# Graph attention: one exponential per head and tile, with the leaky line ahead of it

## The diff under test

A unit now lies in one buffer of five and is worked on in place. For heads 0 to 2, DVE forms max(a_dst, 0.2 a_dst - 0.8 a_src) from a kept fifth of a_dst; with a_src added in the exponential's bias that is the leaky score. For head 3, ScalarE forms relu(-0.8 a_dst - 0.8 a_src) and GpSimd adds a_dst to it, which is the same value. One exponential follows, in place, and DVE's product with the tile of C, in place too. Four messages and sums are kept instead of two, two tiles of C instead of three, and DVE works two units ahead with the leaky line.

```diff
--- before.py
+++ after.py
@@ -827,7 +827,7 @@
         now = sb("gat_best_now", [P, 2, HEADS])
         best_all = sb("gat_best_all", [P, 4])
         bias_up = sb("gat_bias_up", [P, NT * HEADS])
-        bias_down = sb("gat_bias_down", [P, NT * HEADS])
+        src_part = sb("gat_src_part", [P, NT * HEADS])
         params, turned, copied, used, ready, back = (sig[k] for k in ("params", "turned", "out", "used", "to_act", "from_act"))
         with nc.Block() as block:
             @block.sync
@@ -962,7 +962,7 @@
                 link(dve.tensor_tensor(best_all[:, 3:4], best_all[:, 1:2], best_all[:, 2:3], ALU.max))
 
                 link(dve.tensor_scalar(bias_up[:, :], a_src[:, :], best_all[:, 3:4], None, ALU.subtract))
-                link(dve.tensor_scalar(bias_down[:, :], a_src[:, :], 0.2, best_all[:, 3:4], ALU.mult, ALU.subtract))
+                link(dve.tensor_scalar(src_part[:, :], a_src[:, :], -0.8, None, ALU.mult))
                 link.done()
 
             @block.gpsimd
@@ -973,13 +973,22 @@
         pooled.passed(1)
 
 
-        R = 3
+        R = 2
         REAL = N_NODES + 1
         TAIL = 64
-        down = (xt, st["norm_work"])
-        with (nc.sbuf_tensor("gat_exp", [P, 2, NP], FP32) as expd,
-              nc.sbuf_tensor("gat_share", [P, 2, NP], FP32) as share, nc.sbuf_tensor("gat_den", [P, 2, 2], FP32) as den,
-              nc.sbuf_tensor("gat_message", [P, 2, HD], FP32) as message, nc.sbuf_tensor("extremes_blank", [P, 2 * FEAT], FP32) as blank):
+        LAST = HEADS - 1
+        UNITS = NT * HEADS
+        KEEP = 4
+        with (nc.sbuf_tensor("gat_fifth", [P, LAST, NP], FP32) as fifth, nc.sbuf_tensor("gat_slot", [P, NP], FP32) as slot_more,
+              nc.sbuf_tensor("gat_den", [P, KEEP, 2], FP32) as den,
+              nc.sbuf_tensor("gat_message", [P, KEEP, HD], FP32) as message, nc.sbuf_tensor("extremes_blank", [P, 2 * FEAT], FP32) as blank):
+            work = (xt, out, st["norm_work"], st["ring"][:, R, :], slot_more)
+            SLOTS = len(work)
+            lifted, bent, pool_lifted, fifths = (signal(nc, st, "gat_" + name) for name in ("lifted", "bent", "pool_lifted", "fifths"))
+
+            def cell(n, width):
+                return work[n % SLOTS][:, 0:width]
+
             ring = st["ring"]
             exped, shared, scaled, spent, joined, inverted = sig["from_act"], sig["shared"], sig["scaled"], sig["used"], sig["dve"], sig["to_act"]
             with nc.Block() as block:
@@ -992,7 +1001,7 @@
                     for t in range(R):
                         load(t, t, 0)
 
-                    sp.wait_ge(joined.sem, joined.at(4))
+                    sp.wait_ge(joined.sem, joined.at(SLOTS + 2))
                     sp.dma_start(st["extremes"][EP - TAIL * P:EP, :].rearrange("(c p) w -> p c w", p=P),
                                  blank[:, :].unsqueeze(1).to_broadcast((P, TAIL, 2 * FEAT))).then_inc(params.sem, 16)
                     for t in range(R, NT):
@@ -1001,58 +1010,77 @@
 
                 @block.scalar
                 def _(act):
-                    def scale_message(t, n, par):
+                    def scale_message(n):
                         act.wait_ge(inverted.sem, inverted.at(n + 1))
-                        act.activation(message[:, par, :], dyn_tile(wh, t, HD), ACT.Copy, scale=den[:, par, 1:2]).then_inc(scaled.sem, 1)
-
-                    def exps(t, slot, turn):
-                        for h in range(HEADS):
-                            n = t * HEADS + h
-                            if not isinstance(n, int) or n >= 2:
-                                act.wait_ge(shared.sem, shared.at(n - 1))
-                            act.activation(expd[:, h % 2, 0:N_NODES], a_dst[:, h, 0:N_NODES], ACT.Exp, bias=bias_up[:, bass.ds(n, 1)])
-                            act.activation(down[h % 2][:, 0:N_NODES], a_dst[:, h, 0:N_NODES], ACT.Exp, bias=bias_down[:, bass.ds(n, 1)],
-                                           scale=0.2).then_inc(exped.sem, 1)
-                            if not isinstance(n, int) or n >= 1:
-                                if not isinstance(n, int) or n >= 3:
-                                    act.wait_ge(spent.sem, spent.at(n - 2))
-                                scale_message(t if h else t - 1, n - 1, 1 - h % 2)
-                    unrolled(act, R, exps)
-                    last_head = NT * HEADS - 1
-                    scale_message(NT - 1, last_head, last_head % 2)
+                        if n >= KEEP:
+                            act.wait_ge(spent.sem, spent.at(n - KEEP + 1))
+                        act.activation(message[:, n % KEEP, :], dyn_tile(wh, n // HEADS, HD), ACT.Copy, scale=den[:, n % KEEP, 1:2]).then_inc(scaled.sem, 1)
+
+                    def bend(n):
+                        if n >= SLOTS:
+                            act.wait_ge(spent.sem, spent.at(n - SLOTS + 1))
+                        act.activation(cell(n, N_NODES), a_dst[:, LAST, 0:N_NODES], ACT.Relu, bias=src_part[:, n:n + 1], scale=-0.8).then_inc(bent.sem, 1)
+
+                    for h in range(LAST):
+                        act.activation(fifth[:, h, 0:N_NODES], a_dst[:, h, 0:N_NODES], ACT.Copy, scale=0.2).then_inc(fifths.sem, 1)
+                    for n in range(UNITS):
+                        t, h = divmod(n, HEADS)
+                        if h == LAST:
+                            act.wait_ge(pool_lifted.sem, pool_lifted.at(t + 1))
+                        else:
+                            act.wait_ge(lifted.sem, lifted.at(t * LAST + h + 1))
+                        act.activation(cell(n, N_NODES), cell(n, N_NODES), ACT.Exp, bias=bias_up[:, n:n + 1]).then_inc(exped.sem, 1)
+                        if n >= 1:
+                            scale_message(n - 1)
+                        if h == 0:
+                            bend(n + LAST)
+                    scale_message(UNITS - 1)
+
+                @block.gpsimd
+                def _(pool):
+                    for t in range(NT):
+                        n = t * HEADS + LAST
+                        pool.wait_ge(bent.sem, bent.at(t + 1))
+                        pool.tensor_tensor(cell(n, N_NODES), cell(n, N_NODES), a_dst[:, LAST, 0:N_NODES], ALU.add).then_inc(pool_lifted.sem, 1)
 
                 @block.vector
                 def _(dve):
 
-                    dve.memset(share[:, :, N_NODES:NP], 0.0).then_inc(joined.sem, 1)
-                    dve.memset(expd[:, :, N_NODES:REAL], 1e-16).then_inc(joined.sem, 1)
-                    dve.memset(ring[:, :, N_NODES:REAL], 1.0).then_inc(joined.sem, 1)
+                    for one in work:
+                        dve.memset(one[:, N_NODES:NP], 0.0).then_inc(joined.sem, 1)
+                    dve.memset(ring[:, 0:R, N_NODES:REAL], 1.0).then_inc(joined.sem, 1)
                     dve.memset(blank[:, :], 0.0).then_inc(joined.sem, 1)
-                    dve.wait_ge(joined.sem, joined.at(4))
-
-                    def invert(n, par):
+                    dve.wait_ge(joined.sem, joined.at(SLOTS + 2))
+                    for one in work:
+                        dve.memset(one[:, N_NODES:REAL], 1e-16).then_inc(joined.sem, 1)
+                    dve.wait_ge(joined.sem, joined.at(2 * SLOTS + 2))
+
+                    def share(n, slot):
+                        dve.wait_ge(exped.sem, exped.at(n + 1))
+                        if n >= KEEP:
+                            dve.wait_ge(scaled.sem, scaled.at(n - KEEP + 1))
+                        dve.scalar_tensor_tensor(cell(n, REAL), cell(n, REAL), 1.0, ring[:, slot, 0:REAL], ALU.min, ALU.mult,
+                                                 accum_out=den[:, n % KEEP, 0:1]).then_inc(shared.sem, 1)
                         dve.wait_ge(shared.sem, shared.at(n + 1))
-                        dve.reciprocal(den[:, par, 1:2], den[:, par, 0:1]).then_inc(inverted.sem, 1)
-
-                    def shares(t, slot, turn):
-                        dve.wait_ge(loaded[slot].sem, loaded[slot].at((turn + 1) * 16))
-                        for h in range(HEADS):
-                            n = t * HEADS + h
-                            par = h % 2
-                            if not isinstance(n, int) or n >= 1:
-                                invert(n - 1, 1 - par)
-                            dve.wait_ge(exped.sem, exped.at(n + 1))
-                            dve.tensor_tensor(expd[:, par, 0:N_NODES], expd[:, par, 0:N_NODES], down[par][:, 0:N_NODES], ALU.max).then_inc(joined.sem, 1)
-                            if not isinstance(n, int) or n >= 2:
-
-                                dve.wait_ge(spent.sem, spent.at(n - 1))
-                            dve.wait_ge(joined.sem, joined.at(n + 5))
-
-                            dve.scalar_tensor_tensor(share[:, par, 0:REAL], expd[:, par, 0:REAL], 1.0, ring[:, slot, 0:REAL], ALU.min, ALU.mult,
-                                                     accum_out=den[:, par, 0:1]).then_inc(shared.sem, 1)
-                    unrolled(dve, R, shares)
```

(25 more changed lines are left out.)

## What the kernel has to compute

```
Wh = features @ W.T + b                      # 3125 x 32
a_src = Wh @ att_src.T;  a_dst = Wh @ att_dst.T   # 3125 x 4
e = a_src[src] + a_dst[dst]                  # one score per edge and head
e = jnp.where(e > 0, e, 0.2 * e)             # the leaky line
e = e - jnp.max(e)
exp_e = jnp.exp(e)
denom = segment_sum(exp_e, src)
alpha = exp_e / (denom[src] + 1e-16)
out = segment_sum(Wh[src][:, None, :] * alpha[:, :, None], dst)
```

## The kernel as it stood

| | |
|---|---|
| time, median of 3 (range) | 6161.21 us (6158.68 to 6165.28) |
| the profiled execution: time, span | 6164.42 us, 6162.6 us |
| the attention's main stage, from the first exponential to the last products | about 1865 to 2583 us, 718 us |
| busy in that stage: DVE, ScalarE, TensorE, GpSimd | 690.1, 591.6, 557.5, 0.0 us |
| granted TensorE clock in that stage | 0.99 of full speed |

### One profiled run, no edit

The page is one execution under the profiler, slowest core; times in us unless marked ns, Lnnn a source line. Parts: engine busy times, 40 slices in busy tenths (PEclk is TensorE's granted clock), DMA queues, the critical chain, the costliest instruction groups (busy, mean ns, idle before and its releaser), DMA issues. The chain is left out here.

```text
span 6162.6 us, 68792 instructions
## 1 busy us (share of the span) xinstructions
PE 4298.9 (70%) x18076; PEld 2478.1 (40%) x18077; DVE 3742.0 (61%) x4042; ACT 1977.6 (32%) x3489; POOL 2993.2 (49%) x3009
## 2 busy tenths in 40 slices
PE   5888778995006777695677767777777776777766
PEld 3444434553001222253444444444444444444443
DVE  7988762003998999804555555655555565555556
ACT  0122220002217888603333332333333333333332
POOL 5777751000000000003777777377777737777772
PEclk9999998995558999997898898889898898888897
DMA  2455568771323111164888888378888838888882
GB/s 57 120 160 166 183 191 290 272 269 54 117 96 127 57 58 53 39 248 157 254 250 252 250 248 245 107 249 250 252 249 254 246 106 248 249 252 252 249 254 78
DMA packets 724453, 1156.69 MB, mean 188 GB/s; under 512 B 74911, under 2 KB 578952, under 8 KB 704766
## 3 DMA queue, kind: packets, MB, share of 16 engines
q1 hardware_dynamic: 619758, 935.41, 45.1%
q0 software_dynamic: 104592, 220.10, 14.0%
HBM read 749.33 MB, written 405.88 MB: 187 GB/s over the span
## 5 line engine op out<-in xcount | busy, mean ns | idle before, releaser
L1423 POOL DMA_INDIRECT gathered<-P,src_cols x2352 | 2228.3, 947 | 716.4 <-issue 689.1
L1545 DVE TENSOR_TENSOR_SCAN running<-pen_rows,running,ps 128x512 f32<-128x512 bf16 x1170 | 1434.2, 1267 | 1309.6 <-PE ps L1471 1279.8
L1597 ACT COPY run_rows<-ps 128x512 f32<-128x512 f32 x1176 | 631.0, 588 | 2050.6 <-PE ps L1434 2050.6
L1464 PE MATMUL ps<-span_counts,powers 128*128 128x448 f32 x2100 | 1016.0, 612 | 33.9 <-ACT powers L1577 16.9
L1471 PE MATMUL ps<-ident,gathered 128*128 128x128 f32 x2352 | 421.2, 307 | 800.3 <-DMA gathered<-P,src_cols 799.3
L1064 PE MATMUL ps<-gat_share,gat_message 128*32 128x400 f32 x1600 | 557.5, 502 | 524.0 <-ACT gat_message L1006 524.0
L1471 PEld LDWEIGHTS ps<-ident,gathered 128*128 128x128 f32 x2352 | 297.6, 156 | 1171.0 <-DMA gathered<-P,src_cols 931.9
L1434 PE MATMUL ps<-ident,running 128*128 128x128 f32 x4704 | 731.5, 307 | 24.7 <-DVE running L1545 24.4
L313 POOL DMA_INDIRECT blocks_fetched<-unit_rows,step_block_index x496 | 642.5, 1295 | 216.8 <-issue 129.8
L1434 PEld LDWEIGHTS ps<-ident,running 128*128 128x128 f32 x4704 | 632.9, 160 | 36.5 <-issue 26.6
L590 PE MATMUL ps<-ring,stat 128*128 128x400 f32 x1600 | 550.0, 507 | 76.4 <-DMA ring<-A_blocks 47.1
(11 more groups left out here) (305 smaller groups left out, 4516.7 us busy)
## 6 DMA issues: line engine op xcount, KB each, us to landing
extremes<-run_rows SPq DMA_DIRECT2D x588, 512.0 KB
pen_rows<-pens SPq DMA_DIRECT2D x294, 512.0 KB
ring<-A_blocks SPq DMA_DIRECT2D x75, 1600.0 KB, 8.1
span_counts<-C SPq DMA_DIRECT2D x525, 224.0 KB, 4.7
ring<-C SPq DMA_DIRECT2D x50, 1600.0 KB, 6.9
C<-stage_c SPq DMA_DIRECT2D x25, 1600.0 KB, 7.6
A_blocks<-stage_a SPq DMA_DIRECT2D x25, 1600.0 KB
ring<-C SPq DMA_DIRECT2D x25, 1562.5 KB, 7.2
```

The costliest lines, as they stand in the source:

```text
L1423: pool.indirect_dma_start(out=got[:, step % GU, q, :], out_offset=None, in_=st["P"], in_offset=bass.IndirectOffsetOnAxis(ap=st["src_cols"] ...
L1464: last = pe.matmul(ps[:, SUM + i, 0:SPAN], powers[:, u % 2, i, :], counts[:, u, :], start=start, stop=isinstance(turn, int) and turn == TU ...
L1545: last = dve.tensor_tensor_scan(run[:, u % 2, i, :], pen[:, half, i, u % 2 * EI:(u % 2 + 1) * EI], ps[:, IN + u % 2, :], start, ALU.add, op)
L1597: act.copy(rows[:, u, :, i, :], ps[:, BACK + 2 * (u % 2) + i, :].rearrange("p (q f) -> p q f", f=FEAT)).then_inc(s_rows.sem, 1)
```

## Expected

The prediction took DVE to bound the stage: 24.6 us a tile plus 6.0 us of addition taken in turns, 30.6 us, costs 60 us in 25 tiles and 3 us at the start: 6224 us. It predicted 6225 us, range 6068 to 6255.

## Measured

The edit cost 0.95% of the run time.

The changed kernel takes 6220.11 us (6219.69 to 6223.58) against 6163.21 us for the kernel before in the same measurement: ratio 1.0095, 95% interval 1.0077 to 1.0112. It is slower by 57 us. Its profiled execution has a span of 6221.8 us.

A forecast was written before the change was run, and what follows sets the result against it.

The forecast's parts named there:

- DVE sets the pace: In the stage that changes, DVE is never left waiting; one unit takes 7.1 us from one maximum to the next.
- Without a collision about 90 us come back: Over 25 tiles, DVE's shorter tile gives back about 90 us, less some 3 us for the stage's first passes: 6073 us.
- The predicted tile of DVE: DVE's work per tile falls from 28.2 us to 4 x 3.56 + 3 x 3.45 = 24.6 us.
- the two engines overlapped freely: Rival: GpSimd's addition and DVE's passes overlap freely or nearly, giving 6073 us; chance of a faster kernel 0.37.
- TensorE and ScalarE still fit: In the stage, ScalarE falls from eight long passes a tile to five, and TensorE's 22.3 us a tile still fits.
- The addition and DVE's two-input passes take turns: GpSimd's addition for the fourth unit adds its 6.0 us to DVE's tile: 6224 us; held likelier, 0.6.
- The addition takes 6.0 us: GpSimd's addition reads two inputs one after the other, 0.97 ns each, over 3125 elements: 6.0 us, an estimate.
- The two sizes cancel: The forecast's sum under taking turns: DVE's tile becomes 30.6 us, 2.4 us over before, 60 us in 25 tiles.
- 3 us at the start: The first passes of the stage cost some 3 us, counted in both the 6073 us and the 6224 us case.

## Looking back

### Why the prediction was right, and where two of its sizes were off

The main cause: GpSimd's addition, which reads SBUF, and DVE's passes with two SBUF inputs took turns, and DVE is what the stage waits for. With the addition cut to one column and all else left, the kernel took 6058.46 us against 6220.11 us: the addition costs 162 us, where the rest of the change, above all one long pass of DVE less in each tile, gives back 105 us (6163.06 to 6058.46 us). A leaky pass is here DVE's maximum that forms the leaky score of a head, a product its multiplication by the tile of C.

- DVE sets the pace: right. In the changed kernel DVE's products and leaky passes follow each other with no wait for another engine's data from the first product on. With four leaky passes a tile on DVE and no GpSimd work the time from DVE's first product to its last reciprocal was 683.6 us against 702.0 before, and the kernel took 6142.4 us.
- Without a collision about 90 us come back, less 3 us for the start, 6073 us: right in kind, too small. With the addition cut to one column 105 us came back. The predicted tile of DVE was 24.6 us. The trace of that run has 3.53 us from a product to the next instruction and 3.38 from a leaky pass to the next, 4 x 3.53 + 3 x 3.38 = 24.3 us, and the first two leaky passes are made ahead of the first product. The predicted 3.56 us for a product lies between the 3.53 and 3.61 us of the trace before. Two sums were slightly off: 4 x 7.1 us is 28.4 and not 28.2 (702.0 us over 25 tiles are 28.1), and 4 x 5.6 us is 22.4 and not 22.3. Had the two engines overlapped freely, about 6058 us would have come out, below the stated range of 6068 to 6255 us.
- TensorE and ScalarE still fit: right. With the addition cut to one column TensorE is busy 511 of 600 us, and behind its first product DVE waits for neither.
- The addition and DVE's two-input passes take turns: right, and given a chance of 0.6 only. The leaky pass that the addition met took 9.80 us in place of 3.46. A GpSimd fill of the same size that reads nothing cost nothing (6059.39 us, the product above it at 3.41 us), and a DVE pass with one SBUF tensor ran beside the addition in 3.45 us. The Trainium skill, SBUF — State Buffer, section "Who interferes with whom", says the same of each: DVE's second SBUF input and GpSimd's reads contend; a GpSimd instruction that only writes does not contend with it, and a DVE instruction with at most one SBUF input does not contend with GpSimd, as long as it is outside the modes in which DVE uses both its ports. The traces agree with all three for the instructions named here.
- The addition takes 6.0 us, twice the rate of a one-input GpSimd instruction: too low. Where it began just ahead of a DVE pass and had nothing to wait for, it took 6.79 us; where it came behind a running product it took 8.36 us and ended 6.65 us after that. DVE lost 6.34 us a tile to it. The Trainium skill, GPSIMD Engine Reference, section "3.1 Elementwise — side-by-side cycle accounting", has 4497 ns for the addition of two f32 tensors of 2048 elements; by that 3125 would take 6.9 us, an estimate that the trace bears out.
- The two sizes cancel: predicted 24.6 + 6.0 = 30.6 us a tile, measured 24.3 + 6.3 = 30.6. That the sum of 6224 us came so near is luck to that extent.
- 3 us at the start: 2.0 there, 12.5 us from the stage's first issue to the first product against 10.6, and 2.6 us that weren't foreseen at the end, where the last products reach TensorE closer together (3.54 us apart, before 7.04): 8.9 us from the last reciprocal to the copy out of PSUM, before 6.3.

Put together: 102.5 us off the time from DVE's first product to its last reciprocal without the waiting (702.0 to 599.5), 158.7 us of waiting for GpSimd, and 4.6 us at the two ends: 61 us, beside 59 in the spans and 57 in the medians.

### What to carry to other kernels

As far as these runs show, GpSimd work that reads SBUF is free beside a DVE pass that reads one SBUF tensor, and beside passes that read two most of its length comes back as DVE time: 6.34 of 6.79 us, here for a pass that costs DVE 3.4 us. Such a wait doesn't stand in the idle column: look for one operation of one shape with two durations (3.46 and 9.80 us), and don't trust a group's mean. To overlap the two, choose which DVE pass the other engine meets and hold it there with a wait: with one of DVE's passes cut to one SBUF input, in a place where the addition met another pass, nothing was won (6221.24 us), and with one wait more, which held the addition to that pass, some 80 us (6140.36 us). Even that is no better than the fourth pass left on DVE (6142.4 us): the addition lasts about twice as long as the pass laid beside it, and the product behind waits 3.3 us for the rest.

### What the runs showed that was not expected

GpSimd takes 8.0 us to add a constant to 3125 f32 columns, counted from the end of the DVE product that it ran into, longer than the 6.79 us for adding a second tensor, and 2.70 us to fill them. DVE's pass ended 1.4 us behind the first of these and 3.27 us behind the second, so by its 3.46 us it could begin about 2 us before the end of the one and only about at the end of the other.

TensorE's granted clock in the stage went from 0.99 to 0.87 of full speed in the changed kernel. There it stood idle for up to 7.7 us at a time, waiting for messages, once a tile; with the addition cut to one column it stood idle for 1.3 us at most and the clock was 0.99. 0.87 is a mean over the stretch, between the two levels of 1.2 and 2.4 GHz: in one tile it was 1.00 while TensorE worked (2212 to 2224.4 us), and after 7.04 us of idle time 0.50 in its first matmuls (2231.3 to 2235 us). DVE never waited for TensorE in the changed kernel.
